# Returning the experts' rows: scatters by block with indices that travel, instead of stores and gathers

### What does this kernel compute?

```python
x = _layernorm(x + attention(x, Wq, Wk, Wv))
x = _layernorm(x + gated_cross_attention(x, ctx, igate_w, igate_b, fgate_w, fgate_b, out_w))
x = _layernorm(x + ffn(x, W_A, W_B, W_up, W_down))

def ffn(x, W_A, W_B, W_up, W_down):                 # E, K, H, F, R = 8, 2, 128, 256, 64
    gate_hidden = jnp.einsum('nh,erh->ner', x, W_A)
    scores = jnp.sqrt(jnp.sum(gate_hidden * gate_hidden, axis=-1))
    topk_scores, topk_idx = jax.lax.top_k(scores, K)
    w = softmax(topk_scores) spread over the 8 experts
    g = jnp.einsum('ner,efr->nef', gate_hidden, W_B)
    up = jnp.einsum('nh,efh->nef', x, W_up)
    y = jnp.einsum('nef,ehf->neh', jax.nn.silu(g) * up, W_down)
    return jnp.einsum('neh,ne->nh', y, w)
```

### What was edited?

GpSimd makes two tables of numbers at the start: for each token the number of its pair of rows in a new buffer `yt_d` (sorted by token), and for each sorted slot its own number. Each row that is scattered for sorting is two elements longer: it carries the token's number and the slot of the higher of its two copies. After a chunk is loaded, VectorE works out the target row of each of its slots in three operations (`ids`); slots that hold no token go to rows of their own below `SPARE`. As soon as a block's result is in SBUF, GpSimd scatters its 128 rows to `yt_d` (`return`). When all blocks of a unit are back, SyncE loads the rows of each group with one plain load (`yload`), and VectorE combines them. Each unit has its own buffers in HBM, all cleared at the start. Result rows wait in eight slots of a block each. All strings in `ORDER` change.

```diff
-    xs_d = [nc.dram_tensor(f"xs_d{i}", [MBLK * 128, D], F32).ap() for i in range(2)]
-    ys_d = [nc.dram_tensor(f"ys_d{i}", [MBLK * 128, D], F32).ap() for i in range(2)]
+    W = D + 2
+    xs_d = [nc.dram_tensor(f"xs_d{u}", [BLOCKS[u] * 128, W], F32).ap() for u in range(LAST)]
+    SPARE = (MBLK + 1) * 128
+    yt_d = [nc.dram_tensor(f"yt_d{u}", [SPARE + 2 * n * N, D], F32).ap() for u, n in enumerate(UNITS[:LAST])]
...
-                "y": [(("ystore", q), "S") for q in chunks],
-                "f": [(("gather", k), "G") for k in batches] +
-                     [step for i in range(UNITS[u]) for step in
-                      [(("combine", k), "V") for k in range(i * G, i * G + G)] +
+                "y": [(("return", k), "G") for k in blocks],
+                "f": [step for i in range(UNITS[u]) for step in
+                      [(("yload", i), "S")] + [(("combine", k), "V") for k in range(i * G, i * G + G)] +
                       [(("stats", i), "V"), (("rstd3", i), "G"), (("finish", i), "A"), (("store", i), "S")]],
...
-                elif step[0] == "ystore":
-                    j = CHUNK0[u] + step[1]
-                    dst, n = slots_of(j, ys_d)
-                    sp.wait_ge(*y_sb(BLOCK0[u] + step[1] * CH + n - 1))
...
-                    sp.dma_start(dst, ysb[j % 2][:, 0:n, :]).then_inc(ys_stored.of(j), 16)
+                elif step[0] == "yload":
+                    i, g = step[1], FIRST[u] + step[1]
+                    if i == 0:
+                        for slot in range(YS):
+                            sp.wait_ge(returned[slot], 16 * returns_of(slot, BLOCK0[u] + BLOCKS[u] - 1))
+                        if u:
+                            sp.wait_ge(*acc_out(FIRST[u] * G - 1))
+                    rows = yt_d[u][SPARE + 2 * i * N:SPARE + 2 * (i + 1) * N, :]
+                    sp.dma_start(y_tok[:, i * G:(i + 1) * G, :, :], rows.rearrange("(k p t) d -> p k t d", p=S, t=2))\
+                        .then_inc(y_loaded.of(g), 16)
...
+                elif step[0] == "numbers":
+                    pool.iota(numbers[0][:, 0:MB], pattern=[[2 * S, MB]], base=SPARE, channel_multiplier=2).then_inc(token_step, 1)
+                    pool.iota(numbers[1][:], pattern=[[S, MBLK]], base=1, channel_multiplier=1).then_inc(token_step, 1)
+                    pool.wait_ge(prep_out, len(NAMES))
...
-                elif step[0] == "gather":
-                    k = step[1]
-                    if k == 0:
-                        pool.wait_ge(*ys_stored(CHUNK0[u] + CHUNKS[u] - 1))
...
-                    for pos, t in ((pos_lo, yl), (pos_hi, yh)):
-                        pool.indirect_dma_start(t[:, k, :], None, ys_d[u % 2][0:BLOCKS[u] * 128, :],
-                                                bass.IndirectOffsetOnAxis(ap=pos[u % 2][:, k:k + 1], axis=0))\
-                            .then_inc(gathered[k], 16)
+                elif step[0] == "return":
+                    n, q = BLOCK0[u] + step[1], step[1] // CH
+                    pool.wait_ge(*ids_out(CHUNK0[u] + q))
+                    pool.wait_ge(*y_sb(n))
+                    pool.indirect_dma_start(yt_d[u], bass.IndirectOffsetOnAxis(
+                        ap=ids[:, (CHUNK0[u] + q) % IDS, step[1] % CH:step[1] % CH + 1], axis=0),
+                        ysb[:, n % YS, :], None).then_inc(returned[n % YS], 16)
...
-                    if k % CH == 0 and j >= 2:
-                        act.wait_ge(*ys_stored(j - 2))
-                    act.copy(ysb[j % 2][:, k % CH, :], psT[:, 0:128]).then_inc(y_sb.sem, 1)
+                    if n >= YS:
+                        act.wait_ge(returned[n % YS], 16 * returns_of(n % YS, n - 1))
+                    act.copy(ysb[:, n % YS, :], psT[:, 0:128]).then_inc(y_sb.sem, 1)
...
+                elif step[0] == "ids":
+                    j = CHUNK0[u] + step[1]
+                    n = blocks_in(u, step[1])
+                    dve.wait_ge(*xs_loaded(j))
...
+                    k = step[1] * CH
+                    dve.tensor_tensor(is_high[:, 0:n], xs[j % 2][:, 0:n, W - 1], slotnum[:, k:k + n], ALU.is_equal)\
+                        .then_inc(high_out.sem, 1)
+                    dve.wait_ge(*high_out(j))
+                    dve.tensor_tensor(row_id[:, 0:n], xs[j % 2][:, 0:n, D], is_high[:, 0:n], ALU.add).then_inc(row_out.sem, 1)
+                    dve.wait_ge(*row_out(j))
+                    dve.tensor_tensor(ids[:, j % IDS, 0:n], row_id[:, 0:n], slotnum[:, k:k + n], ALU.max)\
+                        .then_inc(ids_out.sem, 1)
```

More of the change, by code:

```diff
@@ L31 @@
 ORDER = {
[L32 to L49, removed]
@@ L50 @@
-    "S": "llclllbbbblxxlxbbbbxbbybbxbbbybxbbybbbbybbbybbyxxxbbbbxbbybbxbbybfbxbbfybbxbbybbxbbybbbybbxbxbybbyxb"
-         "bbbxbbybbxbbybbxfbbfybbfbybbyyfff",
+    "T": "appppaaaapapappjppppappjqppppajmaaaaumjaumaumumqumuuuaqmujuumuaquuuauaqqmjaamujmuuamuuaqhuuuqmhaumjh"
+         "uuamuahuqamuajhuaumqmjuamuuamuquuuhuqmhaumjhuuamuahuaqmuajhaujuaqrammumumuuuhuqmuhuumaqhujmuahuumuaa"
+         "huaumaqmjuamuuamuxqjghuguamujhudmqghugmuudajhuxqmuhuuaumqdmamudmuuguaqadughuugudmghqxmadhamdghgmujhd"
+         "adgxguujrdgdguqdgdgxudgdguugdajuaadaxadggaqdagdgjddxggadgdgxjmdgmdugmujmuhudgqmudhxumudhugqmguhuudug"
+         "qmuduhguduxmqdmgmugmduugudqhugmudhxumduhqgmghdgmdghdgxudgrdguuuqdgdgxudgdguudgdgxudgdgdgddxggdgdgxdg"
+         "dgdgdgxhdgdgdgdgxhdgdgdgdgxedgdgdgdexhehedgheedegeedgeoeedgeeoedeeeoeeeeoeeeoeeeoeeeoeo",
@@ new lines @@
+    "A": "aaaaaapppppppappjpppapjmaaaaumaumumumuuumunamuuumujuauuunaamjamuamuuamuuhuuunmhaumhuuamujhuamuajuhun"
+         "maamuamuumuuuuhunmhaumhuuamujhuamuajhauaunammumumuuuhumuhunmauhuwmujhuuamuaauhunmaamuamuujmuxghuugam"
+         "uhunmjhudgmuudauhxgmujuuhunmadmamuduumugadughuuamudghgxmadnhmdghgmuhdadgxguudgdgudgdgxudgjdgdaguujwu"
+         "naadxaadggadgdgddxggadgdgxmdjmudgmugmujhudgmudhxumuduhngmgufuuhudgmuduhgudunxmdmgmugmduuugdhugmudhxu"
+         "mudnhfgmghdgmdghdgxudgdguuudgdgxudwgdguudgdgxundgdgdgddxggdgdgxdgdgdgdgxhdgdgdgdgxhdfgdgdgdgxedgdgdg"
+         "dxhehfdeghedegeedwgeedgefedeeeeeeeefeeeeeff",
@@ new lines @@
+    "V": "vpapvpppaaavjpjjqaaqaqqaqqnjqqjnnvqjaqnqanqahnaqhqnjhqjqhahnqjvaqnqqnahnaqhqnhjqjhqahrnrqnqqnaahqjvq"
+         "ahnqwjhqnjqhwanhqaqnanqahqjxgjghnqqxjnhqhqgghxnqxqjvngqnqaghvagqhgqxnhahgaghrggrggxqqgngjwgjggjnwaag"
+         "gaggxnaxggxnggjqxjqggjhqqgffhfffhqqnggxhqnqghgfnfqfqgngxnqqhggffhqqhgxghngghrgrggxngqgqwwggggngggxxg"
+         "gxggngfgxnggffhfgxgfgghgxgggffefgfgfgehehghreegewewgfffeoeffgeeoeeoeeffeffoeefeoeeoeefefofffof",
+    "G": "vcvakkkjckaknkvjkknnankkkjvknnankkkjvwnsnsssaksnsskjsnkknvkaknyjykknyynvykyynayyykwyyssssssssssssyyy"
+         "naynyyyjkyykyvyyyyyykjyyfknykyynyknyykyfyynyywyyssssssssyyyyyyyyyyynyyynyyyyyyyfyyyyyyyyfyewyeyyefye"
+         "eefeeff",
@@ L52 @@
+    "S": "llclllbbbblxxlbbxbbxbbbbxbbbxbbbbbbbbbbbxxbxbbbbxbbfbxbbffbbxbbbbxbfbbbbxbbbbbbbbbxxbbxbbbbfxbbbbxbb"
+         "bbxbffbbbbbbffffffff",
 }
@@ L114, in decoder_kernel @@
     AHEAD = 4
+    IDS = 8
     BLOCKS = [(2 * n * N + E * 127) // 128 for n in UNITS[:LAST]] + [0]
@@ L194, in decoder_kernel @@
         blocknum = sb("blocknum", [1, MBLK, E - 1])
-        zeros = sb("zeros", [128, 4, D])
+        zeros = sb("zeros", [128, 1, W])
+        numbers = [sb(f"numbers{i}", [S, MBLK], I32) for i in range(2)]
+        ids = sb("ids", [128, IDS, CH], U32)
+        is_high = sb("is_high", [128, CH])
+        row_id = sb("row_id", [128, CH])
+        slotnum = sb("slotnum", [128, MBLK])
         y_out = [sb(f"y_out{i}", [S, G, D]) for i in range(2)]
@@ L203, in decoder_kernel @@
         outw_s = sb("outw_s", [128, D])
-        x2 = [sb(f"x2_{i}", [S, MB, D]) for i in range(3)]
-        wa_r = x2[0][0:R, 0:E, :]
-        wb_n = x2[1][:, 0:E, :].rearrange("f e (k r) -> f e k r", k=FB)
+        x2w = [sb(f"x2_{i}", [S, MB, W]) for i in range(3)]
+        x2 = [t[:, :, 0:D] for t in x2w]
+        flat_x2 = [t[:].rearrange("p k w -> p (k w)") for t in x2w]
+        wa_r = flat_x2[0][0:R, 0:E * D].rearrange("r (e d) -> r e d", e=E)
+        wb_n = flat_x2[1][:, 0:E * FB * R].rearrange("f (e k r) -> f e k r", e=E, k=FB)
         wa_n = sb("wa_n", [128, AC, D])
@@ L210, in decoder_kernel @@
         wup_n = y_rows[:, 0:E * FB, :].rearrange("f (e k) h -> f e k h", k=FB)
-        chunk_rows = sb("chunk_rows", [128, 4 * CH, D])
-        wdn_n = chunk_rows[:].rearrange("h (e k) f -> h e k f", k=FB)
+        chunk_rows = sb("chunk_rows", [128, 2 * CH * (W + D)])
+        wdn_n = chunk_rows[:, 0:4 * CH * D].rearrange("h (e k f) -> h e k f", e=E, k=FB)
         qk_w = sb("qk_w", [D, D])
@@ L328, in decoder_kernel @@
         w_lo = [sb(f"w_lo{i}", [S, MB]) for i in range(2)]
-        xs = [chunk_rows[:, i * CH:(i + 1) * CH, :] for i in range(2)]
+        xs = [chunk_rows[:, i * CH * W:(i + 1) * CH * W].rearrange("p (k w) -> p k w", w=W) for i in range(2)]
         expert_w = [sb(f"expert_w{i}", [D, 2, F]) for i in range(AHEAD)]
@@ L333, in decoder_kernel @@
```

(97 more changed lines are left out.)

### What does the profiler show before the change?

The page is one execution under the profiler, slowest core; times in us unless marked ns, Lnnn a source line. Parts: engine busy times, 40 slices in busy tenths (PEclk is TensorE's granted clock), DMA queues, the critical chain, the costliest instruction groups (busy, mean ns, idle before and its releaser), DMA issues. The chain is left out here.

```text
span 523.3 us, 9639 instructions
## 1 busy us (share of the span) xinstructions
PE 417.2 (80%) x2713; PEld 288.6 (55%) x2738; DVE 357.3 (68%) x1085; ACT 251.9 (48%) x665; POOL 296.5 (57%) x358
## 2 busy tenths in 40 slices
PE   3897987987777788899986987898958885999760
PEld 2564543543444446567765654677747673675440
DVE  1435688787787869768983669887726675556961
ACT  1336654763634567556453546465434433532231
POOL 7432175565387875352678888743670778106851
PEclk9858999987879979999987999899998998899996
DMA  7584101001013032131342244334653564511110
GB/s 193 151 235 117 42 0 42 1 1 41 1 61 107 17 101 102 43 117 66 117 142 100 96 142 130 114 121 162 220 178 103 166 205 129 192 66 47 40 51 20
DMA packets 61363, 52.04 MB, mean 99 GB/s; under 512 B 6640, under 2 KB 49152, under 8 KB 61312
## 3 DMA queue, kind: packets, MB, share of 16 engines
q1 hardware_dynamic: 57728, 44.08, 26.5%
q0 software_dynamic: 3584, 7.35, 4.9%
HBM read 16.34 MB, written 14.88 MB: 60 GB/s over the span
## 5 line engine op out<-in xcount | busy, mean ns | idle before, releaser
L1016 PE MATMUL psG<-xsT,expert_w 128*128 128x128 f32 x616 | 88.0, 289 | 10.8 <-issue 5.4
L1016 PEld LDWEIGHTS psG<-xsT,expert_w 128*128 128x128 f32 x616 | 77.7, 198 | 26.4 <-issue 15.4
L1032 PE MATMUL psT<-dwT,hidden_rows 128*128 x308 | 52.6, 295 | 17.8 <-DVE hidden_rows L1620 10.0
L1032 PEld LDWEIGHTS psT<-dwT,hidden_rows 128*128 128x128 f32 x308 | 43.2, 199 | 32.8 <-issue 31.9
L706 POOL TENSOR_TENSOR hrstd<-hvar,minushalf 128x16 f32<-128x16 f32 x16 | 46.9, 2933 | 24.3 <-DVE hvar L1404 24.3
L1140 ACT ACTIVATE decay<-psM 128x512 f32<-128x512 f32 x64 | 38.3, 598 | 39.8 <-PE psM L912 31.4
L1200 ACT ACTIVATE hidden_rows<-psG 128x256 f32<-128x256 f32 x77 | 29.5, 386 | 57.6 <-PE psG L1016 57.3
L697 POOL TENSOR_TENSOR qmask<-x1T,headmask 128x512 f32<-128x512 f32 x32 | 33.6, 1058 | 30.6 <-PE psB L930 26.2
L912 PE MATMUL psM<-decay_x,decay_w 128*128 128x512 f32 x64 | 42.0, 656 | 9.9 <-issue 5.1
L1384 DVE SCALAR_TENSOR_TENSOR cmat<-psB,decay 128x512 f32<-128x512 f32 x52 | 34.6, 683 | 21.0 <-ACT decay L1140 11.9
L1615 DVE SCALAR_TENSOR_TENSOR hidden_rows<-hidden_rows,psG 128x256 f32<-128x256 f32 x77 | 31.8, 413 | 21.4 <-ACT hidden_rows L1200 21.3
(11 more groups left out here) (277 smaller groups left out, 988.9 us busy)
## 6 DMA issues: line engine op xcount, KB each, us to landing
expert_w<-guw SPq DMA_DIRECT2D x77, 256.0 KB, 2.4
chunk_rows<-xs_d SPq DMA_DIRECT2D x17, 256.0 KB
ys_d<-chunk_rows SPq DMA_DIRECT2D x17, 256.0 KB
xs_d<-zeros SPq DMA_DIRECT2D x14, 256.0 KB, 3.6
xin<-in_x SPq DMA_DIRECT2D x8, 256.0 KB, 3.0
cin<-in_ctx SPq DMA_DIRECT2D x8, 256.0 KB, 3.3
out<-y_out SPq DMA_DIRECT2D x8, 256.0 KB, 2.3
chunk_rows<-in_L_ffn_W_down SPq DMA_DIRECT2D x1, 1024.0 KB, 6.3
```

The source lines that it names most:

```text
L1016: ins = pe.matmul(psG[n % 2][:, c0:c0 + S], expert_w[n % AHEAD][:, s, f * 128:(f + 1) * 128], xsT[j % 2][:, i, :], start=True, stop=True)
L1032: ins = pe.matmul(psT[:, 0:128], hid[n % 2][:, f * S:(f + 1) * S], dwT[:, bass.ds(e, 1), f, :].rearrange("f a d -> f (a d)"), start=(f == ...
```

### How fast was the old version?

| | |
|---|---|
| median of 3 runs | 523.29 us (518.64 to 525.35) |
| profiled execution: its own time, its span | 525.01 us, 523.3 us |
| mean granted TensorE clock | 0.915 |
| TensorE (PE) busy | 417.2 us, 80% |
| VectorE (DVE) busy | 357.3 us, 68% |
| GpSimd (POOL) busy | 296.5 us, 57% |
| ScalarE (ACT) busy | 251.9 us, 48% |
| moved by DMA | 52.04 MB |

### What was predicted before the run?

TensorE was taken to bound the kernel where the change acts, busy 24.0 of the 28 us after the last sorted block. Sum: 523.3 - 5 (middle) - 6 (tail) + 2 (roots behind scatters), giving 514 us, range 500 to 527.

### What happened to the run time?

Change in run time: +1.0%.

| | before | after |
|---|---|---|
| median of 7 runs each | 523.29 us | 528.01 us |
| ratio of times | | 1.010, 95% interval 1.006 to 1.014 |
| profiled execution, its span | 523.3 us | 526.6 us |
| mean granted TensorE clock | 0.915 | 0.928 |
| TensorE busy | 417.2 us | 414.2 us |

What follows compares the result with a forecast made beforehand.

Steps and rivals of the forecast that it cites:

- GpSimd works off 26 us more in its idle stretches: GpSimd, over all blocks: 77 scatters for 56 gathers, 26 us more, mostly in idle time; 2 us for roots behind scatters.
- The gains of 11 us: Time off the path: 5 us from TensorE's wait for ScalarE in the middle unit's gathers, 6 us in the tail.
- TensorE's wait of 6.2 us at the middle unit's gathers: Middle unit: TensorE's 6.2 us wait for ScalarE, lying in the gathers, shrinks; 5 us taken off in the sum.
- The tail was to become 6 us shorter: After the last sorted block: loads land by about 480 instead of 499.3; 8 us at most, 6 taken.
- VectorE, SyncE and the clearing: 60 tiny VectorE operations, SyncE minus 17 stores plus 7 loads, 1 to 2 us together; clearing 62 to 77 blocks, off path.
- The strongest other way: In GpSimd's order, waiting scatters delay masks and roots; half of 26 us on path, no middle gain, about 530 us; no separate chance.

### Why was the prediction wrong?

The forecast was 514 us in 500 to 527, faster; measured were 528.01 us against 523.29, a ratio of 1.010 (1.006 to 1.014). The main cause is GpSimd's occupation by the 77 new scatters. In a version of the changed kernel that has 16 result slots and issues its loads together (ratio 1.012), putting plain stores by SyncE in place of the scatters gave 0.993. Giving GpSimd its waits for the blocks back, still with nothing to issue, gave 1.000. Giving it also a stand-in of 1.17 us for each scatter gave 1.010. So the scatters' place on GpSimd costs 1.8%, 9.6 us, and nearly all of that returns with no scatter in the kernel.

- **GpSimd works off 26 us more in its idle stretches, and 2 us of it reach the path.** This is the step that failed. The forecast put 2 us on the path, for roots that stand behind scatters. The count and the price were right (1.26 us each, 77 us busy in all), the term was mis-sized: 9.6 us for 2. The forecast took a mean, one block every 3.6 us against 1.26 us of issue. But GpSimd works in order and its other work is not spread evenly. The series of 24 scatters that sorts the second unit's rows holds it for 30.3 us, and the overdue returns follow it among masks and roots until 325.8 us. The third unit's series, on which all of that unit's blocks hang, then starts later: at 386.6 us in the changed kernel, 388.0 with the stand-in, 379.7 with the waits alone. Most of that lateness came by way of VectorE, whose routing for this series was finished at 384.9, 386.2 and 379.5 us. VectorE's waits for factors that GpSimd makes from roots were 10.2 us in all with the stand-in and 3.3 with the waits alone; that fits, though a sum of waits is not yet a path. Of the 1.7% between no GpSimd part at all and the full stand-in, 1.0% came with the instructions' time and 0.7% with the waits in order; the second figure is at the edge of what the intervals hold, and the traces place no such loss.
- **The gains of 11 us were 3.6.** With no scatter on GpSimd at all the kernel was only 0.7%, 3.6 us, faster than the kernel before, where the forecast took 5 us in the middle and 6 in the tail. So the miss of 14 us has two parts of like size: 7.6 us more of price and 7.4 less of gain, with 1 us off, as that kernel's form with scatters has 1.012 and the changed kernel 1.010. The second part holds whatever else the change costs, too. In that kernel the tail was 7 us shorter, but the last block came 3.6 us later than before, and the third unit's series began at 380.2 us instead of 367.5, both times when VectorE had finished the routing. These near 13 us come with the rest of the change, the new interleaving or the added work, and not with scatters on GpSimd; no run separates them.
- **The result slots were not in the sum.** Rows are kept in eight slots until they are sent home, and during that series none is sent. ScalarE waited 18.3 us in four waits for a slot, TensorE 14.0 us for ScalarE. With 16 slots and nothing else the kernel took 524.77 us, ratio 1.005: half a per cent, near 3 us. The waits look like more than they are worth, since the next thing that TensorE needs, the next unit's first chunk, hangs on the end of the same series (8.6 us of waits with 16 slots and the early loads).
- **TensorE's wait of 6.2 us at the middle unit's gathers was to shrink.** At its place it vanished, but TensorE's waits for the same copy by ScalarE grew from 6.8 to 14.0 us over the execution. The 5 us that I took for it were not gained: the run of gathers had gone, and another run on the same engine, that of the sorting scatters, held TensorE up by way of the full slots.
- **The tail was to become 6 us shorter.** The size held, as a stretch: from the last block's first products to the end it is 47.2 us, was 54.2. But the whole stretch begins 10.3 us later.
- **VectorE, SyncE and the clearing were to cost 1 to 2 us together.** Not tested alone. SyncE lost 20 stores and not 17, as three smaller ones stand in a row of their own. VectorE's busy time grew by 7.7 us; the kernel with plain stores still had the index operations, the longer rows and the larger clearing, and was 0.7% faster than the kernel before.
- **The strongest other way** that the forecast named, scatters that wait for their block in order and half of the 26 us on the path, about 530 us, is close to what happened, at 528: its mechanism is the one that the runs show, with 9.6 us for its 13. It should have been the main case. The trace of before had the evidence: ScalarE stood 6.0 us for factors that GpSimd worked out only behind a series of gathers, and TensorE 6.2 us for ScalarE.

The granted clock is not the cause: its mean was higher after the change, 0.928 against 0.915.

The Trainium skill, "Perfetto Trace Analysis", section "DMA Instruction — SWDGE (GPSIMD)", says that the end recorded for such a transfer on GpSimd is that of writing descriptors, and not that of moving data. The traces agree: a scatter shows 0.96 us on GpSimd and lands 2.6 us (median) after issue. The same page of the Trainium skill, section "DMA Optimizations", says that where writing descriptors is the bottleneck, spreading transfers over the engines that can issue them may help; the run with SyncE's plain stores shows the worth of it here, 1.8%, though those stores don't place rows by index.

The early loads point the same way on another queue. With all loads of a unit's rows issued together, so that none stood behind a store, the kernel took 530.80 us, 0.7% more than the changed kernel, though a load of 4.25 us had stood in the last chain of waits. The middle unit's three went out just ahead of a chunk of the third unit's rows, for which VectorE then waited 3.2 us at once, where the longest such wait from 400 us on had been 0.3. No run took this wait away alone, so that it is the cause is not shown.

What stays open: how much of the time is the new interleaving in `ORDER`, which no run undid, above all the near 13 us by which the third unit's series begins later even with plain stores; and whether GpSimd's instructions in another order would keep the tail's 7 us without the loss.

### What carries over to other kernels?

Price work that goes to an engine working in order by where it lands in that engine's order, not by its mean load: look for the longest run of instructions that it must finish (here 30.3 us), and ask what fills up meanwhile and who starts after it. A wait of 14.0 us in a profile may be worth 3, if the next thing waited for hangs on the same engine; double the buffer and see which wait takes its place. To price an engine's occupation, put stand-ins of equal length in its place, and waits alone beside them.

### What did the runs show of the hardware?

- A scatter of 128 rows by index and a gather of as many cost GpSimd the same: 0.96 and 0.94 us busy, 0.30 us between two in a run, for rows of 520 bytes as of 512.
- A power of 128x5 elements takes GpSimd 1.17 us and served as a stand-in: the kernel with it and the one with real scatters differ by 0.1%, within both intervals. The scatters' 77 transfers of single rows cost no more here than 77 plain stores of the same bytes by SyncE, as far as the intervals tell.
- Behind three loads of 512 KB in a row the loads that SyncE issued next came later: two full chunks landed in 5.7 us (median from 420 to 450 us), where 3.1 us were seen with the loads spread.
